# RWKV stage of a six-stage kernel: straight-line order over both pairs, plain FP32 matmuls, folded shift

## Chip, cores and metric

One core of a Trainium2 chip runs the whole program in one launch. The metric is the device time of one execution in microseconds (us). Engines are named as in the profile: PE (TensorE), DVE (VectorE), ACT (ScalarE), POOL (GpSimd), SP (the queue that issues the DMAs).

## What is computed

Six stages follow one another over x, 8 sequences of 256 tokens with 128 channels: a mixture-of-experts layer (`ffn0`), RWKV time mix and channel mix (`rwkv`), `ffn0` again, a second mixture of experts (`ffn1`), a state-space layer (`mamba`), `ffn1` again. The change is in the second stage, with a small edit in the first:

```python
y = layernorm(x)                      # the layer's input; z = layernorm(y)*g1 + b1
k, v, r = split(z @ W_tm, 3)
k = k*tmk + y_prev*(1-tmk)            # y_prev: y shifted by one token; v and r alike, r through a sigmoid
# log-sum-exp stabilised recurrence over the 256 tokens, per channel (time_decay w, time_first u)
y2 = y + r * wkv(w, u, k, v)
xn = layernorm(y2)*g2 + b2
kk = (xn @ W_cm)*cmk4 + y2_prev*(1-cmk4)
out = y2 + sigmoid(xn*cmr + y2_prev*(1-cmr)) * (square(relu(kk)) @ W_cp)
x = x + out
```

## The kernel before

The tokens are cut into four blocks of 512 (`NBLK`, `BLK`: two sequences each, `NS`). `rwkv_phase` (L607) writes one instruction list per engine; the lists meet only at semaphores. A loop `Fori(0, NBLK // 2)` runs over two pairs of blocks; inside it each step is issued for `h = 0` and `h = 1`, the two blocks of the pair, and the second pair starts when the first is done.

PE: `turn_ln` (L682) transposes the normalised tokens, `kvr` (through `three_pass`, L98 to L100) multiplies by W_tm, `turn_x2` (L695) and `turn_ln2` (L701) transpose for the second layer norm, `channel` multiplies by W_cm (`grow`) and W_cp (`shrink`), `turn_out` (L731) goes back to tokens. Each product takes three passes over operands split into a high and a low fp32r part. ACT copies out of PSUM, makes high parts (L761, L797, L814), multiplies the shifted tokens (`mixes`, L767), and takes Exp, Ln and Tanh (L772 to L806). DVE normalises (L855, L856, L957), makes low parts (L862, L963, L985), mixes (L869), runs the three scans of the recurrence (L876, L886, L910) with the elementwise steps between them up to `add_x` (L936) and `wrap_x` (L941), takes shift and square of the channel mix (L974, L980) and adds into x (L999). POOL takes the powers of the layer norms (L1078 to L1105), three subtractions per block (L1089, L1093, L1097) and low parts of the squares (L1112).

The weights of the stage are loaded and split during the first stage: `rw_set.load` sits in the SP queue between the fourth and fifth gate row of block 0 (`rows`, L569, which issues the gate rows that POOL's `weigh`, L503, waits for), as 3 weight loads (L71) and 11 vector loads (L74). `SPLIT_SLOTS` gives the places of the nine splits, three of them for this stage. A stage starts when every engine has left the stage before it.

Of the kernel before, what the change touches and what calls it, by code (L numbers as in the profile page):

```python
# [606 lines left out]
def rwkv_phase(nc, counts, spare, sb, ps, x, xt, consts, w, v):  # L607
# [9 lines left out]
    T1 = SEQ + 1  # L617
    c = counts
    credit = {"r_out": 1}
    for name, k in credit.items():  # L620
        c[name].base += k
    with ExitStack() as ctx:
        def tiles(name, shape, dt=F32):
            return [ctx.enter_context(sb(f"rw_{name}{h}", shape, dt)) for h in range(2)]
# [1372 lines left out]
```

## Time and profile before

| | us |
|---|---|
| median of 3 runs (lowest to highest) | 842.56 (840.31 to 845.16) |
| the profiled execution | 841.33 |
| its span, first to last instruction | 839.6 |
| RWKV stage in it, first DVE instruction to the end of the last | 151.5 |
| mean granted TensorE clock (share of 2.4 GHz) | 0.897 |

The rows below come from that one execution. In a timeline row the first number is the start and the second the time from the first start to the last end of the merged instructions; a record of an instruction contains some 0.08 to 0.17 us that overlap the next one, so where instructions follow each other the distance of two starts is the price of one.

### The profile page before, as it was taken

Reading aid. Unit: us, or ns where it says so; the run is one execution under the profiler, and the core shown is the slowest. Engines: PE = TensorE matmul, PEld = TensorE weight load, DVE = VectorE, ACT = ScalarE, POOL = GpSimd, SP = SyncE. Lnnn points to the kernel's source line nnn. Section 1 sums busy time; section 2 is a strip of 40 time slices with the busy share of each in tenths; the row PEclk is TensorE's granted clock in tenths of the full one; section 3 lists DMA queues with packets and bytes.
Section 4 is the critical chain, followed back from the end, with each engine's and each line's share of the span. In section 5 each row is a group of like instructions: output and inputs, shape, how many; then the busy total and the mean of one; then the engine's idle time right before and its main releaser. Section 6 shows DMA issues by size and latency. Waiting matters only on the chain. (4 is left out here: it accounts for less than half of the span.)

```text
span 839.6 us, 12507 instructions
## 1 busy us (share of the span) xinstructions
PE 673.5 (80%) x3968; PEld 511.7 (61%) x3968; DVE 609.9 (73%) x1353; ACT 419.5 (50%) x739; POOL 360.5 (43%) x421
## 2 busy tenths in 40 slices
PE   0889983136406699999999967699999997699997
PEld 0667762124304367777777847577777775477785
DVE  3778765889788787888987775745565655688785
ACT  2546652532543255555555545545555553455554
POOL 1457786414135266664563552412222210265455
PEclk9999995659657799999999997679999998799999
DMA  5234620000000032331322210000000000132222
GB/s 144 87 124 150 189 66 0 1 0 0 0 0 0 0 121 84 101 102 63 89 79 63 87 26 0 1 1 2 3 0 0 0 0 2 41 107 69 80 88 73
DMA packets 32322, 42.87 MB, mean 51 GB/s; under 512 B 5136, under 2 KB 14992, under 8 KB 32272
## 3 DMA queue, kind: packets, MB, share of 16 engines
q1 hardware_dynamic: 32272, 42.26, 16.5%
q8 instruction: 24, 0.39, 0.2%
q14 instruction: 26, 0.21, 0.1%
HBM read 40.94 MB, written 1.31 MB: 50 GB/s over the span
## 5 line engine op out<-in xcount | busy, mean ns | idle before, releaser
L503 POOL TENSOR_TENSOR p_prod<-p_p,p_gate_row 128x512 f32<-128x512 f32 x128 | 201.8, 1585 | 139.5 <-DVE p_p L389 89.3
L303 ACT ACTIVATE p_sil<-p_ps_a 128x512 f32<-128x512 f32 x176 | 105.4, 599 | 142.3 <-PE p_ps_a L100 139.2
L394 DVE TENSOR_TENSOR p_hlo<-p_prod,p_hhi 128x512 fp32r<-128x512 f32 x176 | 150.7, 857 | 1.7 <-ACT p_hhi L312 1.4
L389 DVE TENSOR_TENSOR p_p<-p_sil,p_ps_b 128x512 f32<-128x512 f32 x128 | 87.4, 682 | 63.1 <-ACT p_sil L303 53.5
L312 ACT CAST p_hhi<-p_prod 128x512 fp32r<-128x512 f32 x176 | 108.0, 614 | 19.6 <-POOL p_prod L503 19.6
L98 PE MATMUL p_ps_acc<-p_hhi,w_downhi 128*128 128x512 f32 x176 | 71.3, 405 | 4.1 <-DVE p_hlo L394 4.0
L98 PE MATMUL p_ps_a<-xt_hi,w_uphi 128*128 128x512 f32 x176 | 74.6, 424 | 0.0
L98 PE MATMUL p_ps_b<-xt_hi,w_uphi 128*128 128x512 f32 x176 | 71.0, 403 | 0.4 <-DVE p_prod L389 0.4
L100 PE MATMUL p_ps_a<-xt_hi,w_uplo 128*128 128x512 f32 x176 | 70.3, 400 | 0.0
L100 PE MATMUL p_ps_b<-xt_hi,w_uplo 128*128 128x512 f32 x176 | 70.3, 399 | 0.0
L99 PE MATMUL p_ps_a<-xt_lo,w_uphi 128*128 128x512 f32 x176 | 70.2, 399 | 0.0
L99 PE MATMUL p_ps_b<-xt_lo,w_uphi 128*128 128x512 f32 x176 | 70.2, 399 | 0.0
L100 PE MATMUL p_ps_acc<-p_hhi,w_downlo 128*128 128x512 f32 x176 | 69.5, 395 | 0.0
L99 PE MATMUL p_ps_acc<-p_hlo,w_downhi 128*128 128x512 f32 x176 | 69.4, 394 | 0.0
L1549 DVE TENSOR_TENSOR mb_sm<-mb_sm,mb_c 128x512 f32<-128x512 f32 x64 | 43.7, 688 | 31.9 <-ACT mb_off L1438 23.0
L1288 PE MATMUL mb_c<-mb_bc 64*128 64x128 f32 (+1 forms) x512 | 61.7, 362 | 0.5 <-ACT mb_bc L1420 0.5
L1556 DVE SCALAR_TENSOR_TENSOR mb_sm<-mb_d,mb_later 128x512 f32<-128x512 f32 x64 | 41.2, 685 | 27.0 <-PE mb_d L1263 27.0
L1420 ACT COPY mb_bc<-mb_c 128x1024 f32<-128x1024 f32 x32 | 32.3, 1011 | 53.5 <-PE mb_c L100 53.5
L1691 POOL TENSOR_TENSOR mb_mv<-mb_widehi,mb_own 128x512 fp32r<-128x512 f32 x16 | 16.5, 1051 | 88.7 <-PE mb_d L1263 67.7
L1288 PEld LDWEIGHTS mb_c<-mb_bc 64*128 64x128 f32 x512 | 40.8, 195 | 21.1 <-issue 18.5
L1435 ACT ACTIVATE mb_sm<-mb_sm 128x512 f32<-128x512 f32 x64 | 40.4, 632 | 18.7 <-DVE mb_sm L1556 16.8
L695 PE MATMUL rw_ba<-ident,rw_x 128*128 128x128 f32 x16 | 3.9, 428 | 53.8 <-DVE rw_x L936 53.8
(328 smaller groups left out, 1519.6 us busy)
## 6 DMA issues: line engine op xcount, KB each, us to landing
p_gate_row<-gate_rows SPq DMA_DIRECT2D x128, 256.0 KB, 3.3
w_rawbuf<-in_L_ffn_fc_w_dram SPq DMA_DIRECT2D x3, 512.0 KB, 6.2
w_rawbuf<-in_L_ffn_w_dram SPq DMA_DIRECT2D x3, 512.0 KB, 6.0
out_dram<-x SPq DMA_DIRECT2D x4, 256.0 KB, 3.8
w_rawbuf<-in_L_ffn_shared_w_dram SPq DMA_DIRECT2D x3, 256.0 KB, 5.0
mb_xraw<-in_L_attn_W_B_dram SPq DMA_DIRECT2D x1, 512.0 KB, 4.9
mb_xraw<-in_L_attn_W_C_dram SPq DMA_DIRECT2D x1, 512.0 KB, 5.0
gate_rows<-p_gates_t SPq DMA_DIRECT2D x16, 16.0 KB, 1.4
```

Of the source, the lines that this page charges most:

```text
L98: pe.matmul(out, weights[0], moving[0], start=start, stop=False)
L99: pe.matmul(out, weights[0], moving[1], start=False, stop=False)
L100: return pe.matmul(out, weights[1], moving[0], start=False, stop=stop)
L303: nc.scalar.activation(sil[:, u % 2], ps_a[:, u % 2], ACT.Silu).then_inc(c["sil"].sem, 1)
L312: nc.scalar.copy(hhi[:, u % R], prod[:, u % R]).then_inc(c["hhi"].sem, 1)
L389: nc.vector.tensor_tensor(dst, sil[:, u % 2], ps_b[:, u % 2], ALU.mult).then_inc(c["p1"].sem, 1)
L394: nc.vector.tensor_tensor(hlo[:, u % R], prod[:, u % R], hhi[:, u % R].bitcast(F32), ALU.subtract).then_inc(c["hlo"].sem, 1)
L503: G.tensor_tensor(prod[:, u % R], p1[:, u % 2], gate_row[:, e % ROWS], ALU.mult).then_inc(c["prod"].sem, 1)
L1288: last = pe.matmul(half(q, t, more)[:, k, 0:SEQ - t * P], bc[h][state, r, j, bass.ts(t, P)], bc[h][state, 2 + r, j, t * P:SEQ], start=True ...
L1435: A(sm[q % 2][t][:], sm[q % 2][t][:], ACT.Exp).then_inc(c["m_E"].sem, 1)
L1549: V.tensor_tensor(sm[q % 2][t][:], sm[q % 2][t][:], half(q, t, more)[:, :, 0:P], ALU.mult).then_inc(c["m_read"].sem, 1)
L1556: V.scalar_tensor_tensor(out=sm[q % 2][t][:], in0=ps_d[t][:], scalar=0.0, in1=later[:].unsqueeze(1).broadcast_to([P, 4, P]), op0=ALU.min, ...
```

## The change

The stage is written again, without loops. The first pair (blocks 0, 1) runs its time mix; then the second pair's time mix (blocks 2, 3) is issued between the steps of the first pair's channel mix on all engines; the second pair's channel mix comes last. Weights and activations stay unsplit: every product is one `pe.matmul` on F32 operands in place of three fp32r passes, so high and low parts are no longer made. The vectors tmk, tmv, tmr, cmk are multiplied into the weights once, and the shifted token is added in PSUM by a second matmul with a diagonal matrix (`diag`), for k, v, r of all blocks and for the channel mix of blocks 0 and 1 (`FOLDED = 8` of 16 banks); there ACT takes the positive part (`positive`) and DVE multiplies. For blocks 2 and 3 `shift` and `square` stay on DVE. The recurrence works on the gap between running maximum and key (`gam`), its positive and negative part (`parts`), with one scan over both sequences of a block; POOL no longer takes part in it. The layer-norm applications move from DVE to ACT (`tokens`, `tokens2`, 8 and 4 instructions a block), the residual is added by matmul in `turn_out`. The first stage loses the three splits and gains four broadcast loads (`tmrow` x3, `cmrow`) in the same place of the SP queue.

In the diff below, calls that stand on lines of their own in the file are put on shared lines.

```diff
-    SPLIT_SLOTS = {(1, 6): 0, (1, 7): 1, (1, 8): 2, (2, 6): 3, (2, 7): 4, (3, 5): 5, (3, 6): 6, (3, 7): 7, (3, 8): 8}
+    SPLIT_SLOTS = {(2, 6): 0, (2, 7): 1, (3, 5): 2, (3, 6): 3, (3, 7): 4, (3, 8): 5}
...
+    GROWN, FOLDED = 4, 8
...
+mixed = [ctx.enter_context(ps(f"rw_m{k}", [P, BLK], F32)) for k in range(5)]
+grown = [ctx.enter_context(ps(f"rw_g{k}", [P, BLK], F32)) for k in range(3)]
...
+    def mix(m, q, bank):
+        h = m % 2
+        pe.matmul(bank[:], w["tm"][:, q], zf[h][:], start=True, stop=False)
+        return pe.matmul(seqs(bank[:]), diag[:, q], prev(y0[h]), start=False, stop=True)
...
+    def mix_rec(m):
+        if m:
+            pe.wait_ge(c["r_tr"].sem, c["r_tr"].at(m))
+        mix(m, 2, mixed[4]).then_inc(c["r_r"].sem, 1)
...
+    def grow(m, j):
+        n = GROWN * m + j
+        pe.wait_ge(c["r_zf2"].sem, c["r_zf2"].at(m + 1))
+        if n % 8 == 0:
+            pe.wait_ge(c["r_tok2"].sem, c["r_tok2"].at(m + 2))
+        elif n % 8 == 1:
+            pe.wait_ge(c["r_zf2"].sem, c["r_zf2"].at(m + 2))
+        elif n < FOLDED:
+            pe.wait_ge(c["r_sq"].sem, c["r_sq"].at(n - 1))
+        else:
+            pe.wait_ge(c["r_kx"].sem, c["r_kx"].at(n - 1))
+        bank = kk_bank(n)
+        if n < FOLDED:
+            pe.wait_ge(c["r_wrap"].sem, c["r_wrap"].at(m + 1))
+            pe.matmul(bank[:], w["cm"][:, j], zf2[m % 2][:], start=True, stop=False)
+            pe.matmul(seqs(bank[:]), diag[:, 3], prev(x2[m % 2]), start=False, stop=True).then_inc(c["r_kk"].sem, 1)
+        else:
+            pe.matmul(bank[:], w["cm"][:, j], zf2[m % 2][:], start=True, stop=True).then_inc(c["r_kk"].sem, 1)
...
+    def shrink(m, j):
+        n = GROWN * m + j
+        pe.wait_ge(c["r_sq"].sem, c["r_sq"].at(n + 1))
+        if j == 0 and m:
+            pe.wait_ge(c["r_gate"].sem, c["r_gate"].at(m))
+        pe.matmul(grown[2][:], w["cp"][:, j], sq[n % 2][:], start=j == 0, stop=j == GROWN - 1).then_inc(c["r_vv"].sem, 1)
...
+    def turn_out(m):
+        h = m % 2
+        pe.wait_ge(c["r_gate"].sem, c["r_gate"].at(m + 1))
...
+            part = mixed[4][:, bass.ts(j, P)]
+            pe.matmul(part, x2[h][:, b, 1 + s * P:1 + (s + 1) * P], ident[:], start=True, stop=False)
+            last = pe.matmul(part, tg[h][:, bass.ts(j, P)], half_ident[:], start=False, stop=True)
...
+    turn_in(0); turn_in(1); mix_key(0); mix_key(1); mix_val(0); mix_rec(0); mix_val(1); mix_rec(1);
+    turn_x2(0); turn_x2(1); turn_in(2); turn_in(3); turn_z2(0); turn_z2(1); mix_key(2); mix_key(3);
+    grow(0, 0); grow(0, 1); mix_val(2); shrink(0, 0); grow(0, 2); mix_rec(2); shrink(0, 1); grow(0, 3);
+    mix_val(3); shrink(0, 2); grow(1, 0); mix_rec(3); shrink(0, 3); grow(1, 1); shrink(1, 0); grow(1, 2);
+    turn_out(0); shrink(1, 1); grow(1, 3); shrink(1, 2); shrink(1, 3); turn_out(1); turn_x2(2);
+    turn_x2(3); turn_z2(2); turn_z2(3); grow(2, 0); grow(2, 1); shrink(2, 0); grow(2, 2); shrink(2, 1);
+    grow(2, 3); shrink(2, 2); grow(3, 0); shrink(2, 3); grow(3, 1); shrink(3, 0); grow(3, 2); turn_out(2);
+    shrink(3, 1); grow(3, 3); shrink(3, 2); shrink(3, 3); turn_out(3);
...
+    def tokens(m):
+        h = m % 2
+        act.wait_ge(c["r_rs"].sem, c["r_rs"].at(m // 2 + 1))
+        if m >= 2:
+            act.wait_ge(c["r_tt"].sem, c["r_tt"].at(m - 1))
+        for dst, scale, bias in ((ytok, 1, 5), (ztok, 4, 6)):
+            for j in range(BT):
+                t = m * BT + j
+                last = A(dst[h][:, j], x[:, t], ACT.Identity, bias=rs1[:, bias, t:t + 1], scale=rs1[:, scale, t:t + 1])
+        last.then_inc(c["r_tok"].sem, 1)
...
+    def decays(m):
+        h = m % 2
+        act.wait_ge(c["r_low"].sem, c["r_low"].at(m + 1))
+        A(t1[h][:], t1[h][:], ACT.Exp)
+        A(t2[h][:], t2[h][:], ACT.Exp, scale=-1.0).then_inc(c["r_d"].sem, 1)
+    def logs(m):
+        h = m % 2
+        act.wait_ge(c["r_S"].sem, c["r_S"].at(m + 1))
+        A(sums[h][:, 1:1 + BLK], sums[h][:, 1:1 + BLK], ACT.Ln).then_inc(c["r_ln"].sem, 1)
...
+    def factors(m):
+        h = m % 2
+        act.wait_ge(c["r_low2"].sem, c["r_low2"].at(m + 1))
+        A(t1[h][:], t1[h][:], ACT.Exp)
+        A(t2[h][:], t2[h][:], ACT.Exp, scale=-1.0).then_inc(c["r_e"].sem, 1)
+        A(th[h][:], gam[h][:], ACT.Tanh, bias=v["nuwh"], scale=0.5).then_inc(c["r_th"].sem, 1)
...
+    def receive(m):
+        h = m % 2
+        A(rg[h][:], mixed[4][:], ACT.Tanh, scale=0.5).then_inc(c["r_tr"].sem, 1)
...
+    def shifted(m):
+        h = m % 2
+        act.wait_ge(c["r_wrap"].sem, c["r_wrap"].at(m + 1))
+        if m >= 2:
+            act.wait_ge(c["r_gate"].sem, c["r_gate"].at(m - 1))
+            A(seqs(xpk[h][:]), prev(x2[h]), ACT.Copy, scale=v["omck"])
+        A(seqs(xpr[h][:]), prev(x2[h]), ACT.Copy, scale=v["omcr"]).then_inc(c["r_xp"].sem, 1)
...
+    def tokens2(m):
+        h = m % 2
+        act.wait_ge(c["r_rs2"].sem, c["r_rs2"].at(m + 1))
+        for j in range(BT):
+            last = A(z2tok[h][:, j], grown[h][:, bass.ts(j, P)], ACT.Identity, bias=rs[h][:, 2, j:j + 1],
+                     scale=rs[h][:, 1, j:j + 1])
+        last.then_inc(c["r_tok2"].sem, 1)
...
+    def positive(n):
+        act.wait_ge(c["r_kk"].sem, c["r_kk"].at(n + 1))
+        if n >= 2:
+            act.wait_ge(c["r_sq"].sem, c["r_sq"].at(n - 1))
+        A(kx[n % 2][:], kk_bank(n)[:], ACT.Relu).then_inc(c["r_kx"].sem, 1)
...
+    tokens(0); tokens(1); take_in(0); take_in(1); act.wait_ge(c["r_vec"].sem, c["r_vec"].at(1));
+    decays(0); decays(1); receive(0); receive(1); logs(0); logs(1); tokens(2); tokens(3); factors(0);
+    factors(1); shifted(0); shifted(1); tokens2(0); tokens2(1); take_in(2); take_in(3); take_z2(0);
+    take_z2(1); positive(0); decays(2); positive(1); receive2(0); decays(3); positive(2); receive2(1);
+    positive(3); receive(2); logs(2); positive(4); receive(3); logs(3); positive(5); factors(2);
+    positive(6); factors(3); positive(7); shifted(2); shifted(3); tokens2(2); tokens2(3); take_z2(2);
+    take_z2(3); receive2(2); receive2(3);
...
+    def running_max(m):
+        h = m % 2
                 for b in range(NS):
+            last = V.tensor_tensor_scan(mx[h][:, b, 1:T1], v["w"].broadcast_to([P, SEQ]),
+                                        seqs(key_bank(m)[:])[:, b], LOW, ALU.add, ALU.max)
...
+    def lead(m):
+        h = m % 2
+        V.scalar_tensor_tensor(out=seqs(gam[h][:]), in0=prev(mx[h]), scalar=v["w"], in1=seqs(key_bank(m)[:]),
+                               op0=ALU.add, op1=ALU.subtract).then_inc(c["r_g"].sem, 1)
+    def parts(m, of, done):
+        h = m % 2
+        dve.wait_ge(c[of].sem, c[of].at(m + 1))
+        V.tensor_scalar(t1[h][:], gam[h][:], 0.0, None, ALU.min)
+        V.tensor_scalar(t2[h][:], gam[h][:], 0.0, None, ALU.max).then_inc(c[done].sem, 1)
...
+    def total(m):
+        h = m % 2
+        V.tensor_tensor_scan(sums[h][:, 1:1 + BLK], t1[h][:], t2[h][:], 0.0, ALU.mult, ALU.add).then_inc(c["r_S"].sem, 1)
+    def lead2(m):
+        h = m % 2
+        V.tensor_tensor(gam[h][:], gam[h][:], sums[h][:, 0:BLK], ALU.add).then_inc(c["r_g2"].sem, 1)
...
+    def shift(n):
+        dve.wait_ge(c["r_kk"].sem, c["r_kk"].at(n + 1))
+        V.tensor_tensor(kx[n % 2][:], kk_bank(n)[:], xpk[n // GROWN % 2][:], ALU.add).then_inc(c["r_kx"].sem, 1)
...
+    def square(n):
+        dve.wait_ge(c["r_kx"].sem, c["r_kx"].at(n + 1))
+        if n >= 2:
+            dve.wait_ge(c["r_vv"].sem, c["r_vv"].at(n - 1))
+        if n < FOLDED:
+            V.tensor_tensor(sq[n % 2][:], kk_bank(n)[:], kx[n % 2][:], ALU.mult).then_inc(c["r_sq"].sem, 1)
+        else:
+            V.scalar_tensor_tensor(out=sq[n % 2][:], in0=kx[n % 2][:], scalar=0.0, in1=kx[n % 2][:], op0=ALU.max,
+                                   op1=ALU.mult).then_inc(c["r_sq"].sem, 1)
...
+    def gated(m):
+        h = m % 2
+        dve.wait_ge(c["r_vv"].sem, c["r_vv"].at(GROWN * (m + 1)))
+        V.scalar_tensor_tensor(out=tg[h][:], in0=xpr[h][:], scalar=1.0, in1=grown[2][:], op0=ALU.add,
+                               op1=ALU.mult).then_inc(c["r_gate"].sem, 1)
...
+    for q, om in enumerate(("omk", "omv", "omr", "omck")):
+        V.tensor_scalar(diag[:, q], ident[:], v[om], None, ALU.mult)
+    V.tensor_scalar(half_ident[:], ident[:], 0.5, None, ALU.mult)
+    V.tensor_tensor(w["cm"][:], w["cm"][:], w["cmrow"][:].broadcast_to([P, GROWN, P]), ALU.mult)
+    V.tensor_tensor(w["tm"][:], w["tm"][:], w["tmrow"][:], ALU.mult).then_inc(c["r_prep"].sem, 1)
...
+    measure(0); measure(1); moments(0); moments(1);
...
+    measure(2); measure(3); moments(2); moments(3); running_max(0); running_max(1); lead(0); lead(1);
+    parts(0, "r_g", "r_low"); parts(1, "r_g", "r_low"); total(0); total(1); lead2(0); lead2(1);
+    parts(0, "r_g2", "r_low2"); parts(1, "r_g2", "r_low2"); numerator(0); numerator(1); numerators(0);
+    numerators(1); apart(0); apart(1); blend(0); blend(1); output(0); output(1); received(0); received(1);
+    residual(0); residual(1); wrap(0); wrap(1); measure2(0); measure2(1); moments2(0); moments2(1);
+    running_max(2); running_max(3); lead(2); lead(3); gate_in(0); parts(2, "r_g", "r_low"); gate_in(1);
+    parts(3, "r_g", "r_low"); square(0); total(2); square(1); total(3); square(2); lead2(2); square(3);
+    lead2(3); parts(2, "r_g2", "r_low2"); parts(3, "r_g2", "r_low2"); square(4); numerator(2); gated(0);
+    numerator(3); square(5); numerators(2); square(6); numerators(3); add_out(0); apart(2); square(7);
+    apart(3); blend(2); blend(3); output(2); output(3); gated(1); received(2); received(3); add_out(1);
+    residual(2); residual(3); wrap(2); wrap(3); measure2(2); measure2(3); moments2(2); moments2(3);
+    gate_in(2); gate_in(3); shift(8); shift(9); square(8); square(9); shift(10); square(10); shift(11);
+    square(11); shift(12); square(12); shift(13); square(13); gated(2); shift(14); square(14); add_out(2);
+    shift(15); square(15); gated(3); add_out(3);
...
+    def scale2(m):
+        G.tensor_scalar(r[:, 0], var, LN_EPS, None, ALU.add).then_inc(c["r_c3"].sem, 1)
+        pool.wait_ge(c["r_c3"].sem, c["r_c3"].at(3 * m + 1))
+        G.tensor_tensor(r[:, 1], r[:, 0], half[:, 0:BT], ALU.pow).then_inc(c["r_c3"].sem, 1)
+        pool.wait_ge(c["r_c3"].sem, c["r_c3"].at(3 * m + 2))
+        G.tensor_tensor(r[:, 2], r[:, 1], mean, ALU.mult).then_inc(c["r_c3"].sem, 1)
+        pool.wait_ge(c["r_c3"].sem, c["r_c3"].at(3 * m + 3))
+        G.tensor_scalar(r[:, 2], r[:, 2], -1.0, None, ALU.mult).then_inc(c["r_rs2"].sem, 1)
...
-rw = {n: [owned(rwkv_scope)(f"rw_{n}{s}", [P, k, P], F32R) for s in ("hi", "lo")]
+rw = {n: owned(rwkv_scope)(f"rw_{n}", [P, k, P], F32) for n, k in (("tm", 3), ("cm", 4), ("cp", 4), ("tmrow", 3), ("cmrow", 1))}
+for q, n in enumerate(("tmk", "tmv", "tmr")):
+    vectors.append((rw["tmrow"][:, q], a["L0_attn_" + n].rearrange("q r p -> q (r p)").broadcast_to([P, P])))
+vectors.append((rw["cmrow"][:, 0], a["L0_attn_cmk"].rearrange("q r p -> q (r p)").broadcast_to([P, P])))
+], vectors, raws=[rw[n][:] for n in ("tm", "cm", "cp")])
...
-                   splits=(rw_set, w1_set) if k == 0 else (),
+                   splits=(w1_set,) if k == 0 else (),
```

## Rows read from the trace of the kernel before

**Rows 1.** Busy time by stretch: from:to, length, busy time of each engine (count), clock, DMA
```profile
core 0: us, PE busy (x) PEld busy (x) DVE busy (x) ACT busy (x) POOL busy (x), PEclk, DMA share, GB/s
...
127.90:279.60 151.70, 61.69 (x212) 43.00 (x212) 124.52 (x264) 63.29 (x98) 54.64 (x52) 0.66 0.00 0
```

**Rows 2.** Waits from 128 to 280: who waited for whom, us in total, times, longest
```profile
PE rw_ba L695 <- DVE rw_x L936: 53.8, 2, 26.9
```

**Rows 3.** Timeline of DVE: start, us, engine, line, instruction, count, idle before
```profile
127.98 0.40 DVE L1002 TENSOR_SCALAR rw_vec<-rw_vec 128x1 f32<-128x1 f32 x5 [1.52 <-PEq L164]
...
177.72 0.28 DVE L941 COPY rw_x<-rw_x 128x2 f32<-128x2 f32 x2
...
278.83 0.69 DVE L999 TENSOR_TENSOR x<-rw_b,x 128x512 f32 x1
```

**Rows 4.** Timeline of PE, the key, value and receptance products of the first pair
```profile
144.05 0.79 PE L98 MATMUL rw_ba<-xt_hi,rw_tmhi 128*128 x1 [0.34 <-DVE xt_lo L862]
144.63 0.63 PE L99 MATMUL rw_ba<-xt_lo,rw_tmhi 128*128 x1
145.06 0.63 PE L100 MATMUL rw_ba<-xt_hi,rw_tmlo 128*128 x1
...
148.32 0.40 PE L99 MATMUL rw_ba<-xt_lo,rw_tmhi 128*128 x1
148.55 0.40 PE L100 MATMUL rw_ba<-xt_hi,rw_tmlo 128*128 x1
```

**Rows 5.** Plain FP32 products of the state-space stage: page's groups, then PE timeline
```profile
L1288 PE MATMUL mb_c<-mb_bc 64*128 64x128 f32 (+1 forms) x512 | 61.7, 362 | 0.5 <-ACT mb_bc L1420 0.5
...
561.42 1.13 PE L1288 MATMUL mb_c<-mb_bc 64*128 64x256 f32 x8
562.49 0.65 PE L1311 MATMUL mb_pyt<-mb_sm,mb_xp 128*32 128x128 f32 x16
562.95 0.40 PE L1311 MATMUL mb_pyt<-mb_off,mb_xd 128*32 128x128 f32 x8
```

**Rows 6.** Timeline of SP, POOL and PE around the weight loads of the first stage
```profile
39.11 0.43 SPq L74 DMA_DIRECT2D rw_vec<-in_L_attn_cmk_dram  x1
39.58 1.68 SPq L74 DMA_DIRECT2D rw_vec<-in_L_attn_cmr_dram  x1
...
44.55 1.26 POOL L503 TENSOR_TENSOR p_prod<-p_p,p_gate_row 128x512 f32<-128x512 f32 x1 [3.56 <-DMA p_gate_row<-gate_rows]
...
47.43 0.29 PE L250 MATMUL p_ps_t<-ident,p_gates 128*32 128x128 f32 x1 [3.03 <-POOL p_gates L521]
```

**Rows 7.** Groups of ACT instructions by shape: busy us, mean ns, idle before
```profile
L778 ACT ACT_TABLE_LOAD x2 | 2.6, 1283 | 0.0
L782 ACT ACT_TABLE_LOAD x2 | 2.6, 1283 | 0.0
L758 ACT ACTIVATE rw_zf<-rw_b,rw_vec 128x512 f32<-128x512 f32 x2 | 1.6, 794 | 0.0
L1454 ACT COPY mb_stage<-mb_c 128x32 f32<-128x32 f32 x8 | 1.5, 191 | 0.0
...
L756 ACT COPY rw_y<-rw_b 128x512 f32<-128x512 f32 x2 | 1.2, 587 | 19.8 <-PE rw_b L682 19.8
```

**Rows 8.** Groups of DVE instructions by shape
```profile
L980 DVE SCALAR_TENSOR_TENSOR rw_t<-rw_xpv 128x512 f32<-128x512 f32 x8 | 9.6, 1235 | 0.0
...
L886 DVE TENSOR_TENSOR_SCAN rw_t<-rw_t 128x256 f32<-128x256 f32 x8 | 4.8, 663 | 0.0
...
L915 DVE TENSOR_TENSOR rw_t<-rw_aa,rw_val 128x512 f32<-128x512 f32 x4 | 2.5, 669 | 0.0
...
L1519 DVE TENSOR_SCALAR mb_cut<-mb_grid 128x256 f32<-128x256 f32 x1 | 0.3, 294 | 0.0
```

**Rows 9.** Timeline of POOL, the scale of the second layer norm of block 0
```profile
180.02 0.23 POOL L1103 TENSOR_SCALAR rw_rs<-rw_mom 128x4 f32<-128x4 f32 x1 [10.52 <-DVE rw_mom L951]
180.34 1.04 POOL L1105 TENSOR_TENSOR rw_rs<-rw_rs,minus_half 128x4 f32<-128x4 f32 x1
```

More of the change, by code:

```diff
@@ new lines, in _ @@
+            take_in(3)
+            take_z2(0)
+            take_z2(1)
+            positive(0)
+            decays(2)
+            positive(1)
+            receive2(0)
+            decays(3)
+            positive(2)
+            receive2(1)
+            positive(3)
+            receive(2)
+            logs(2)
+            positive(4)
+            receive(3)
+            logs(3)
+            positive(5)
+            factors(2)
+            positive(6)
+            factors(3)
+            positive(7)
@@ L837, in _ @@
+            shifted(2)
+            shifted(3)
+            tokens2(2)
+            tokens2(3)
+            take_z2(2)
+            take_z2(3)
+            receive2(2)
+            receive2(3)
         @block.vector
@@ new lines, in _ @@
+            lead(0)
+            lead(1)
+            parts(0, "r_g", "r_low")
+            parts(1, "r_g", "r_low")
+            total(0)
+            total(1)
+            lead2(0)
+            lead2(1)
+            parts(0, "r_g2", "r_low2")
+            parts(1, "r_g2", "r_low2")
+            numerator(0)
+            numerator(1)
+            numerators(0)
+            numerators(1)
+            apart(0)
+            apart(1)
+            blend(0)
+            blend(1)
+            output(0)
@@ new lines, in _ @@
+            total(2)
+            square(1)
+            total(3)
+            square(2)
+            lead2(2)
+            square(3)
+            lead2(3)
+            parts(2, "r_g2", "r_low2")
+            parts(3, "r_g2", "r_low2")
+            square(4)
+            numerator(2)
+            gated(0)
+            numerator(3)
+            square(5)
+            numerators(2)
+            square(6)
+            numerators(3)
+            add_out(0)
+            apart(2)
+            square(7)
@@ new lines, in _ @@
+            apart(3)
+            blend(2)
+            blend(3)
+            output(2)
+            output(3)
+            gated(1)
+            received(2)
+            received(3)
+            add_out(1)
+            residual(2)
+            residual(3)
+            wrap(2)
+            wrap(3)
+            measure2(2)
+            measure2(3)
+            moments2(2)
+            moments2(3)
+            gate_in(2)
+            gate_in(3)
+            shift(8)
+            shift(9)
+            square(8)
```

684 lines of the change are left out of this document (292 added, 392 removed).

## The prediction

> **What bounds the kernel now.** I first took the busy times by stretch [rows 1]: in the stage's 151.7 us DVE is busy 124.5, PE 61.7, ACT 63.3, POOL 54.6; no engine is full, and PE's granted clock averages 0.66, so it spends much of the stage at 1.2 GHz. Then the waits [rows 2]: PE stands still 53.8 us in all for the end of the recurrence, twice. The stage is therefore a chain that runs through DVE, with PE idle in the recurrence and DVE slowed in the channel mix. Last the DVE timeline [rows 3]: the stage begins at 127.98, the first pair's recurrence is over at 177.7 and the last addition ends at 279.5. Those three times are what the new schedule is laid against. Everything after 279.5 depends only on x and moves with it.
>
> **Prices.** A pair of starts gives what one instruction holds its engine. An fp32r pass of 512 columns costs 0.43 us at 1.2 GHz and 0.23 at 2.4 [rows 4]; the three passes of a product 1.28 or 0.70. A plain F32 call over the full array is nowhere in the trace. The state-space stage has partial ones, each shown as two records (512 for 256 calls) [rows 5]: four calls of 64 rows and 256 columns take 1.07 us. One at a time that is 0.27 each, 0.54 for 512 columns; two at a time, one in either half of the rows, it is 1.07. Eight calls of 32 output columns take 0.46 for 128 columns each: four at a time that makes 0.92 for 512. The two groups fit each other only if partial calls overlap, so I take 0.87 at 2.4 GHz and 1.74 at 1.2, and keep 0.54 and 1.07 as ends. A rule of the Trainium skill bears on this: FP8 and Floating Point Precision, TensorE Precision Notes, says that true FP32 makes four passes through the array; by it a call is an estimated 4 x 512 columns / 2.4 GHz = 0.85, and the total below would be 1.0 us lower. No run here shows it yet.
>
> DVE, 512 elements: 0.6 (the record of 0.67 less the overlap) [rows 8], 0.65 with PSUM and a scalar; a 256-element scan 0.59, so a 512-element scan 1.15. `parts` has single-source instructions; 256 elements take 0.29, 512 at most twice that, and I take 0.35 each. ACT, 512 elements: 0.5 [rows 7]; a 128-element one with scale and bias per partition lies between 0.19 (32 elements, none) and 0.79 (512, both): the slope of the two copies, 0.83 ns an element, gives 0.27 for 128; scale and bias add up to 0.2, the overlap takes 0.1; I take 0.33, ends 0.2 and 0.4. A table load is 1.3 [rows 7]. `scale2` has the 0.3 and 1.04 of [rows 9] and two more small steps of 0.3: 1.95.
>
> **The first stage.** Four more loads at 0.475 us an issue (the distance of the starts at L74 [rows 6]) put the fifth gate row 1.9 us later. That row is what POOL waits 3.56 for, and PE 3.03 for POOL's gates; PE is full after it, so nothing gives this back: +1.9 (1.5 to 2.5). The removed splits cost nothing where PE was full, and gain nothing.
>
> **First pair, to the end of its recurrence.** Eight tiles of statistics, not sixteen, come first: 2.4. POOL's powers 3.9: 134.3. `tokens(0)`, `tokens(1)`, 16 x 0.33: 139.6. Eight transposes at 1.2 GHz, 1.9: 141.5. Both keys, 4 calls at the low clock: 7.0 less 0.2 overlap, 148.3. Value and receptance, 8 calls at the high clock: 155.3; DVE's maxima and the first scans fit beside them. Tanh, the Ln table, two Ln: 2.9, 158.2. Now the instructions that were moved: `tokens(2)` and `tokens(3)`, 16 on ACT, stand ahead of `factors(0)`, and DVE waits behind them: 5.3. Then the Exp table 1.3 and the Exps of both blocks, 2.65: 167.45. `numerator(1)` 0.6, two scans 2.3, ten steps of 0.6: 176.4. That is 1.4 before the old 177.8. What the shift and the mixing save DVE here is spent on PE and on ACT.
>
> **Between.** Wrap and statistics 2.3, two `scale2` chains one after the other 3.9, `tokens2(1)` 1.4 and `take_in(2)` 1.3: 185.4, when the second pair's key product starts. ACT, in order, holds that back.
>
> **First channel mix with second recurrence.** PE has 28 calls up to `grow(1, 1)`: 24.4, some 2.5 more for the first microseconds at 1.2 GHz (the clock rose 4 us after PE became dense in [rows 4]), and 0.8 for `square(0)`: 213.1. Then a ring: `receive(3)`, the Ln table, `logs(3)`, `lead2(3)`, `parts` twice, `square(4)`, and `numerator(2)`, `gated(0)`, for which `shrink(1, 0)` waits. Counted from the third receptance at 210.5 it is 0.6+1.3+0.5+0.65+1.4+0.6, and with the Exp table behind `positive(5)` 217.4. Two products, `positive(6)`, `factors(3)`: 221.6; DVE then has 6.6 up to `apart(3)`, 2.4 blend and output, 1.9 `gated(1)` and receptance, and waits for `turn_out(1)`, eight 128-column calls at an estimated 0.25 (by their columns 0.22): 235.2 for the last residual, where the old second recurrence ended at 249.3.
>
> **Last channel mix.** The layer norm again 7.6, a transpose and `take_z2` 1.7: products from 243.8. Three at 1.2 GHz and the first `shift` and squares: 250.3. Thirteen calls 11.3, one of them slow 0.9, `turn_out(2)` 2.0, the wait of `shrink(3, 0)` for `gated(2)` behind `square(13)` 1.9, the last square 0.5: 266.9. `gated(3)`, `turn_out(3)`, `add_out(3)` 3.5: 270.4. POOL no longer runs beside DVE, so the squares cost 0.6 and not the 1.2 of L980 [rows 8].
>
> **Sum.** The stage ends at 270.4 against 279.5: -9.1; with +1.9 it is -7.2. The profiled execution's 841.33 becomes 834.1. It lay 1.2 under the median of the runs, so I say 835.4.
>
> A second rule of the Trainium skill is weighed here: ScalarE: Activation LUTs, Table sets: the hidden batching unit, says that one set holds both ln and exp, so that ln then exp needs one load. The rows show a load at L778 and another at L782 in every pass [rows 7]: the trace disagrees for this program. By the page the two Exp loads on the chain would go, 2.6 us: 832.8.
>
> **Rivals.** A: plain calls are near 0.54. Then the first keys come 2.6 and the first logarithms 4.7 earlier, the 28 calls lose about 9 of which the DVE ring keeps 3, the last mix loses 4: 15 in all, 820. For it: the rows of L1288 read one at a time. Against: L1311 would then have to overlap and L1288 not. B, the one that ends slower: the clock stays at 1.2 GHz where I count it high. PE waits between its calls in the ring and in the last channel mix, each wait for one DVE step. A low call costs 0.87 more, so 9 further calls eat the 7.2; 15 of the 29 behind `grow(1, 1)` give +13, 847. For it: 0.66 on average today. Against: PE's work grows from 31 us of passes (132 x 0.23) to 56 us of calls (64 x 0.87), so it has fewer gaps. C: the call is at its upper end, 1.07: 16 low-clock equivalents in the first pair +3, 28 +6, 20 +4: +13, 848. D, that the second pair isn't hidden at all, would need PE's order to be held by something I don't see; it is in the tails.
>
> **Chances.** My forecast 0.55, with its own range 829 to 843 from the ACT price (48 instructions on the chain, 0.07 each: 3.4), the loads and the DVE steps; A 0.18; B 0.15; C 0.12. The range that holds 8 of 10 reaches to all centres: 820 to 848. A measurement of this kernel can tell about 0.5% (4.2 us) from no change: faster than 838.3 are 0.7 of the forecast and A, 0.56; within, the rest of the forecast and a third of B and C, 0.26; slower 0.18.
>
> **What would show it.** Right: PE almost full for 25 us or more after about 185, two calls of a bank 1.75 us apart in starts; first recurrence over near 176; a load-caused PE wait near 5 us at 44; end of stage near 272. Wrong if calls of 512 columns start 0.54 or 1.07 apart, if the clock column shows 0.5 in the ring or the last mix, or if ACT's token instructions cost over 0.4.

## The result, and the profile after

The changed kernel takes 846.36 us (median; 844.48 to 848.65) against 842.37 of the kernel before on the same chip: a ratio of 1.0058, 95% interval 1.0044 to 1.0072. It is slower by 0.6%, where I had said 835.4 and gave "slower" 0.18. The time lies inside the range. The profiled execution took 847.92 us with a span of 846.0 (before 841.33 and 839.6, so a little above its median where the one of before lay a little below).

| stretch, us | before | after | predicted |
|---|---|---|---|
| start to the first DVE instruction of the stage | 127.98 | 133.53 | 129.9 |
| the RWKV stage, to the end of its last addition | 151.5 | 153.3 | 142.4 |
| of it, to the end of the first pair's recurrence | 49.8 | 53.2 | 48.4 |
| of it, to the end of the second pair's recurrence | 121.4 | 116.5 | 107.2 |
| after the stage | 560.1 | 559.2 | 560.1 |

So the 6.4 us between the two spans are +5.5 in the first stage, +1.8 in the stage that was rewritten, -0.9 behind it. Two things went wrong: the first stage lost 5.5 us where the four loads were priced at 1.9, and the rewritten stage gained nothing.

First the sum of the stage, the view and the columns of [rows 1], in the kernel after:

```profile
core 0: us, PE busy (x) PEld busy (x) DVE busy (x) ACT busy (x) POOL busy (x), PEclk, DMA share, GB/s
133.50:286.90 153.40, 91.29 (x256) 47.48 (x256) 75.16 (x188) 61.55 (x117) 15.94 (x32) 0.74 0.00 0
```

DVE has 49 us less to do than in [rows 1], PE 30 more, and no engine is full: a chain again, now one that hops between ACT, PE and DVE. PE's clock averages 0.74, so it is at 1.2 GHz for much of the stage.

The first stage: timeline of SP's queue, then of POOL, then of PE, at the place of [rows 6].

```profile
41.28 1.16 SPq L74 DMA_DIRECT2D rw_tmrow<-in_L_attn_tmk_dram  x1
...
43.90 1.85 SPq L569 DMA_DIRECT2D p_gate_row<-gate_rows  x4
```

```profile
47.89 1.26 POOL L503 TENSOR_TENSOR p_prod<-p_p,p_gate_row 128x512 f32<-128x512 f32 x1 [6.03 <-DMA p_gate_row<-gate_rows]
```

```profile
50.76 0.39 PE L250 MATMUL p_ps_t<-ident,p_gates 128*32 128x128 f32 x1 [5.47 <-POOL p_gates L521]
50.81 0.77 PE L98 MATMUL p_ps_a<-xt_hi,w_uphi 128*128 128x512 f32 x1
51.38 0.63 PE L99 MATMUL p_ps_a<-xt_lo,w_uphi 128*128 128x512 f32 x1
51.81 0.63 PE L100 MATMUL p_ps_a<-xt_hi,w_uplo 128*128 128x512 f32 x1
...
55.95 0.39 PE L98 MATMUL p_ps_b<-xt_hi,w_uphi 128*128 128x512 f32 x1
56.18 0.40 PE L99 MATMUL p_ps_b<-xt_lo,w_uphi 128*128 128x512 f32 x1
```

PE waits 5.47 us where it waited 3.03: 2.4 us more. But look at the distance of the starts behind the wait: 0.43 us a pass up to 55.65, then 0.23 from 55.95 on. The clock is at 1.2 GHz behind the longer wait, and the twelve passes there cost 2.3 us more. In the kernel before, the passes behind the wait of 3.03 are 0.23 apart:

```profile
47.79 0.39 PE L99 MATMUL p_ps_a<-xt_lo,w_uphi 128*128 128x512 f32 x1
48.02 0.40 PE L100 MATMUL p_ps_a<-xt_hi,w_uplo 128*128 128x512 f32 x1
```

Together that is 4.7 of the 5.5. The rest isn't of the loads: PE was 0.9 us late already at 44 us, because its clock had risen at 28.5 us here and at 25.4 in the kernel before. That place varies between executions of the same instructions. The transposes of L232 behind it begin at 30.15 us in the kernel before, at 30.83 in a later run with the same code up to there, and at 31.28 here.

The first pair: timeline of ACT, to be read beside DVE's lines behind it.

```profile
140.84 1.65 ACT L826 ACTIVATE rw_ytok<-x,rw_rs_all 128x128 f32<-128x128 f32 x4 [10.70 <-POOL rw_rs_all L1251]
142.39 1.63 ACT L826 ACTIVATE rw_ztok<-x,rw_rs_all 128x128 f32<-128x128 f32 x4
...
157.08 1.28 ACT L841 ACT_TABLE_LOAD   x1 [6.60 <-DVE rw_t L987]
...
164.44 0.60 ACT L861 ACTIVATE rw_rg<-rw_m 128x512 f32<-128x512 f32 x1 [3.40 <-PE rw_m L678]
165.06 1.28 ACT L847 ACT_TABLE_LOAD   x1
166.35 1.15 ACT L847 ACTIVATE rw_sums<-rw_sums 128x512 f32<-128x512 f32 x2
167.41 1.63 ACT L826 ACTIVATE rw_ytok<-x,rw_rs_all 128x128 f32<-128x128 f32 x4
...
173.68 1.28 ACT L852 ACT_TABLE_LOAD   x1
174.97 0.63 ACT L852 ACTIVATE rw_t<-rw_t 128x512 f32<-128x512 f32 x1
```

```profile
167.02 1.29 DVE L997 TENSOR_TENSOR rw_gam<-rw_gam,rw_sums 128x512 f32<-128x512 f32 x2 [5.12 <-ACT rw_sums L847]
...
176.15 0.69 DVE L1003 TENSOR_TENSOR rw_t<-rw_t,rw_m 128x512 f32<-128x512 f32 x1 [6.50 <-ACT rw_t L853]
```

And PE's product for the second receptance:

```profile
161.10 1.60 PE L677 MATMUL rw_m<-rw_zf,rw_tm 128*128 128x512 f32 x2 [2.21 <-ACT rw_rg L861]
```

DVE stands still 5.12 us for the logarithms and 6.50 for the factors. Most of both waits goes to work that DVE doesn't need yet. Before the first, ACT stands at `receive(1)`, which waits for a PE product that itself waits 2.21 us for ACT's `receive(0)`, since the receptances of both blocks share the bank `mixed[4]`. Before the second, ACT does the 16 `tokens` instructions of the second pair.

The ring and what follows: timeline of PE, a record pair being one F32 call.

```profile
221.98 1.02 PE L728 MATMUL rw_g<-rw_x,rw_diag 128*128 128x512 f32 x2
227.61 2.04 PE L737 MATMUL rw_g<-rw_sq,rw_cp 128*128 128x512 f32 x2 [4.61 <-DVE rw_tg L1090]
229.45 1.91 PE L727 MATMUL rw_g<-rw_zf,rw_cm 128*128 128x512 f32 x2
231.16 1.91 PE L728 MATMUL rw_g<-rw_x,rw_diag 128*128 128x512 f32 x2
232.86 0.59 PE L748 MATMUL rw_m<-ident,rw_x 128*128 128x128 f32 x2
...
244.33 0.79 PE L748 MATMUL rw_m<-ident,rw_x 128*128 128x128 f32 x2 [2.47 <-DVE rw_tg L1090]
...
256.28 1.12 PE L710 MATMUL rw_g<-ident,rw_z2tok 128*128 128x128 f32 x4 [4.82 <-ACT rw_z2tok L877]
```

The wait of 4.61 is the 4.3 that the prediction has for the ring: the chain of ACT and DVE steps whose end `shrink(1, 0)` waits for. Behind it a call takes 1.71 us (229.45 to 231.16), not 0.86, and `turn_out(1)` at 244.33 and the transposes at 256.28 are at the low clock again.

### The profile page after: what moved, and what is told of

Read it like the earlier page. It is cut to its first block and busy times, and to the rows that moved or that the text cites. A ratio compares the mean times of both kernels' runs of the same rounds, so it can differ in the third digit from the quotient of the medians.

```text
span 846.0 us, 12359 instructions
## 1 busy us (share of the span) xinstructions
PE 704.9 (83%) x4012; PEld 518.2 (61%) x4012; DVE 559.0 (66%) x1277; ACT 415.4 (49%) x755; POOL 317.0 (37%) x398
## 5 line engine op out<-in xcount | busy, mean ns | idle before, releaser
L1429 PEld LDWEIGHTS mb_c<-mb_bc 64*128 64x128 f32 x512 | 39.9, 190 | 20.6 <-issue 18.1
L507 POOL TENSOR_SCALAR norm_veps<-norm_moments 128x4 f32<-128x4 f32 x16 | 3.7, 229 | 118.8 <-DVE norm_moments L405 118.5
```

What stands on the lines that cost most here:

```text
L1429: last = pe.matmul(half(q, t, more)[:, k, 0:SEQ - t * P], bc[h][state, r, j, bass.ts(t, P)], bc[h][state, 2 + r, j, t * P:SEQ], start=True ...
```

## Experiments

Twelve runs, in three groups: the loads, the order inside the rewritten stage, and the clock. A ratio is to the kernel before on the same chip; to compare it with the kernel after, set it beside 1.0058. "Stage" is its length in the profiled execution, from the first DVE instruction to the end of the last addition, 153.3 in the kernel after. The stages behind it have the same code in all fourteen kernels and still took 556.0 to 561.4 us in the profiled executions, so a single one says where a wait lies, and the timed runs say what an edit is worth.

**The four loads moved.**

```diff
+        late, vectors = vectors[-4:], vectors[:-4]
...
+        def load_next(sp):
+            w1_set.load(sp, slice(0, 3))
+            for dst, source in late:
+                sp.dma_start(dst, source).then_inc(counts["rw_raw"].sem, 16)
...
-                           loads=(rw_set.load, lambda sp: w1_set.load(sp, slice(0, 3)), load_rest) if k == 0 else (),
+                           loads=(rw_set.load, load_next, load_rest) if k == 0 else (),
```

> The kernel after, with its four broadcast loads taken out of the place between the fourth and fifth gate row and issued behind the second block's gate rows, where the queue stands idle. Theory 'loads and clock': the four loads alone lengthened the PE wait at 44 us from 3.0 to 5.5 us, and the longer wait cost the clock (12 passes at 0.43 instead of 0.23 us, 2.2 us). Then the wait is 3.0 again, the clock stays at 2.4 GHz behind it, the stage ends 4.6 us sooner: about 841.8. Rival 'splits': the first stage got longer because POOL, ACT and DVE no longer do the three splits and the order of POOL's work is another; then the wait stays over 5 us and the time at 846.4.

Measured 844.45 us, 1.0014 (0.9994 to 1.0034): 0.4% less than the kernel after, some 3.7 us by the ratios and 1.9 by the medians. The wait shrank, to 3.46 where 3.0 was expected, yet the clock is low behind it all the same, for nine passes and not twelve:

```profile
48.56 0.28 PE L250 MATMUL p_ps_t<-ident,p_gates 128*32 128x128 f32 x1 [3.46 <-POOL p_gates L521]
48.61 0.58 PE L98 MATMUL p_ps_a<-xt_hi,w_uphi 128*128 128x512 f32 x1
48.98 0.63 PE L99 MATMUL p_ps_a<-xt_lo,w_uphi 128*128 128x512 f32 x1
```

The stage starts at 130.66, 2.9 us sooner. "Splits" is out as the main cause, since the wait follows the loads. The clock part of the first theory failed here.

**The same four loads in the kernel before.**

```diff
+        spare_rows = owned(raw_scope)("rw_spare_rows", [P, 4, P], F32)
+        for q, n in enumerate(("tmk", "tmv", "tmr", "cmk")):
+            vectors.append((spare_rows[:, q], a["L0_attn_" + n].rearrange("q r p -> q (r p)").broadcast_to([P, P])))
```

> The kernel before with the four broadcast loads of the kernel after added in the same place of the queue, into a tile that nothing reads. Theory 'wait and clock': the wait of PE at 44 us grows from 3.0 to 5.0 us or more and the clock falls in it, as it did in the kernel after: 1.9 and 1.5 to 2.2 us, 846. Rival 'wait alone', the step of the prediction: 1.9, 844.3. Rival 'not the loads': 842.4.

Measured 844.12 us, 1.0021 (1.0007 to 1.0035): +1.8 us, which by the timed runs is "wait alone". The profiled execution, the longest of its twelve at 847.25, has a wait of 5.34, the clock low behind it for nine passes, and the stage beginning at 132.62 instead of 127.98.

```profile
50.28 0.40 PE L250 MATMUL p_ps_t<-ident,p_gates 128*32 128x128 f32 x1 [5.34 <-POOL p_gates L521]
...
50.90 0.63 PE L99 MATMUL p_ps_a<-xt_lo,w_uphi 128*128 128x512 f32 x1
51.32 0.63 PE L100 MATMUL p_ps_a<-xt_hi,w_uplo 128*128 128x512 f32 x1
```

Of these 4.6 us the loads account for 4.2, 2.3 of wait and 1.9 of slow passes; for the rest PE was late already. The timed runs leave room for 0.6 to 3.0, so on average the loads cost less than these two profiled executions differ by, and 3.6 (the 846 of "wait and clock") is outside. It may be that the kernel before, too, has a low clock behind its 3.0 us wait in some executions. No trace shows one, so that stays open. What the traces do show: all six profiled executions with the four loads in this place (this one, the kernel after and four of the runs below) have a wait of 4.90 to 5.47 and the low clock behind it.

**All loads ahead of the first gate rows**, in the kernel after and in the kernel before.

```diff
-                rows(n, loads[0] if loads and n == 0 else None)
+                if loads and n == 0:
+                    loads[0](sp)
+                rows(n)
```

> The kernel after, with all 18 loads of the stage issued before the first block's gate rows, in the time in which the queue waits for the first gates (9 to 31 us). Theory: the fifth gate row is issued 9.4 us sooner, PE's wait at 44 us goes altogether, 3.0 + 2.4 + 2.2 = 7.6 us: about 838.8. Rival 'start': the 704 KB then compete with the loads of the first weights, PE starts later by up to 2 us and POOL is what PE waits for at 44 anyway: 842 to 844.

> The kernel before, with its 14 loads issued before the first gate rows in the same way. Theory: only its PE wait of 3.0 us goes, and the clock has nothing to give back: 839.4, ratio 0.9964. Rival 'start': as long as before, 842.4. If it gains as much as the kernel after gains by the same edit, the extra loss of the kernel after was not in the loads.

Measured 838.58 us, 0.9954 (0.9935 to 0.9973) and 838.70, 0.9959 (0.9936 to 0.9982). Against their own originals this is 1.03% or 8.8 us for the kernel after and 0.41% or 3.5 us for the kernel before. PE's wait is 1.47 and 1.43 us, the clock stays up, and "start" is out: PE begins at 20.01 and 20.00, against 20.03 in both kernels without the edit.

```profile
45.96 0.28 PE L250 MATMUL p_ps_t<-ident,p_gates 128*32 128x128 f32 x1 [1.47 <-POOL p_gates L521]
```

The rest of the wait is for POOL, not for a load. With the loads out of the way both kernels take the same time within their intervals, so the rewritten stage as it stands gains nothing. In the two profiled executions it is 152.0 long against 150.4, about the 1.8 longer that it was with the loads in place. How the 0.6% (4.9 us) by which the change loses divides between the loads and the stage isn't settled: the four loads are 1.8 us in the kernel before, 3.7 in the kernel after, and 5.3 by the difference of these two edits.

**ACT's order in the first pair.**

```diff
             receive(0)
-            receive(1)
             logs(0)
             logs(1)
-            tokens(2)
-            tokens(3)
             factors(0)
             factors(1)
+            receive(1)
+            tokens(2)
+            tokens(3)
```

> The kernel after with ACT's order alone changed in the first pair: logs and factors of both blocks stand before receive(1), tokens(2) and tokens(3). Theory 'the order of ACT holds the recurrence': Ln table at 161.0, logs by 163.5, numerator(0) at 167.5 instead of 176.15, first recurrence over 8.6 us sooner and the rest of the stage with it: about 837.8. Rival 'given back': the recurrence ends sooner by as much, but the second pair's products then wait for something else (the ring is set by DVE and ACT, not by when it begins), and the stage ends only some 4 us sooner: 842.

Measured 835.60 us, 0.9918 (0.9887 to 0.9948): 1.4% less than the kernel after. The recurrence is over 43.2 us into the stage instead of 53.2 (-10.0, 8.6 expected), and the stage is 143.1 long, 10.2 shorter: all of it arrives, and "given back" is out. The first theory is right, its size a little low, since `receive(1)` had also held the logarithms (DVE's waits at the two lines shown are now 1.12 and 0.54):

```profile
161.45 1.29 DVE L997 TENSOR_TENSOR rw_gam<-rw_gam,rw_sums 128x512 f32<-128x512 f32 x2 [1.12 <-ACT rw_sums L847]
...
164.63 0.69 DVE L1003 TENSOR_TENSOR rw_t<-rw_t,rw_m 128x512 f32<-128x512 f32 x1 [0.54 <-ACT rw_t L853]
```

**The ring.**

```diff
             positive(4)
+            logs(3)
             receive(3)
-            logs(3)
             positive(5)
...
             square(4)
+            gated(0)
             numerator(2)
-            gated(0)
             numerator(3)
```

> The kernel after with two pairs of instructions exchanged in the ring of the first channel mix: DVE does gated(0) ahead of numerator(2), ACT does logs(3) ahead of receive(3) (one table load of Tanh and one of Ln less, 2.6 us). Theory 'the ring is held by ACT's tables and by the order': logs(3) at 219.4 instead of 222.6, square(4) at 222.1 instead of 225.2, gated(0) at 222.9 instead of 226.8; PE's wait of 4.6 us ends near 0.7, the clock then stays at 2.4 GHz for shrink(1, 0) and grow(1, 2) (2.6 us): 6.5 us in all, 839.9. Rival 'given back': the second recurrence waits for factors(2), whose turn on ACT moves less than the ring, and PE's gaps stay cold: 2 to 3 us, 843.5.

Measured 839.27 us, 0.9968 (0.9943 to 0.9993): 0.9% less than the kernel after; the stage is 145.9, 7.4 shorter (6.5 expected). PE's wait in the ring has all but gone, and with it the fall of the clock:

```profile
220.46 1.10 PE L737 MATMUL rw_g<-rw_sq,rw_cp 128*128 128x512 f32 x2 [0.27 <-DVE rw_tg L1090]
221.39 1.02 PE L727 MATMUL rw_g<-rw_zf,rw_cm 128*128 128x512 f32 x2
```

Two exchanges pay twice: 4.3 us of wait and 2.6 of slow calls. `turn_out(1)`, behind a wait of 2.47, is at the low clock as before.

**The channel mix of the first pair unfolded** (`FOLDED = 0`): `shift` and `square` on DVE as for the second pair, no diagonal matmul, no `positive`.

```diff
-    GROWN, FOLDED = 4, 8
+    GROWN, FOLDED = 4, 0
...
-            positive(0)
...
+            shift(0)
             square(0)
```

> The kernel after with the channel mix of the first pair as that of the second (FOLDED = 0): no diagonal matmul in its eight banks, the shifted token added and the positive part taken on DVE, ACT's eight positive() left out. Theory 'PE is what the dense stretch waits for': eight calls of 0.86 us, six of them ahead of the ring, and ACT no longer stands at positive() before logs(2): 6.9 us and some of the ring, 838. Rival 'DVE': its eight additions of 0.6 us lie ahead of lead2 and the squares in one order, 4.8 us, and give most of it back: 844.

Measured 841.38 us, 0.9986 (0.9956 to 1.0016): 0.7% less than the kernel after, between the two theories; the stage is 149.9, 3.4 shorter. The calls are gone from the dense stretch, and waits have come for part of them, 3.21 us for the first square and 5.59 in the ring, each with calls at 1.2 GHz behind it:

```profile
207.57 1.12 PE L737 MATMUL rw_g<-rw_sq,rw_cp 128*128 128x512 f32 x2 [3.21 <-DVE rw_sq L1073]
...
227.14 2.05 PE L737 MATMUL rw_g<-rw_sq,rw_cp 128*128 128x512 f32 x2 [5.59 <-DVE rw_tg L1082]
```

So this part of the change costs time: by the prices of the prediction, folding puts 6.9 us on PE to take 4.8 off DVE, in a stretch where PE is fuller than DVE (31.6 us busy of 40.6 against 18.1, in the view by stretch below).

**The edits together**, first the three (loads early, ACT's order, the ring), then with `FOLDED = 0`, then with DVE's order changed at the end of the second recurrence.

> Three edits of the kernel after together: all loads before the first gate rows, logs and factors of the first pair ahead of receive(1), tokens(2), tokens(3) on ACT, the two exchanges in the ring. Theory: they lie in three places one behind the other on one chain and add up: 7.8 and 10.8 us as measured alone, 6.5 expected, 821. Rival 'shared': a gain in one place takes a wait of the next (the second pair's products begin sooner, and then wait for POOL or for ACT), the sum is some 5 us less: 826.

> The same three edits with FOLDED = 0. Theory 'PE': with the ring shorter PE is the bound of the first channel mix more than before, and eight calls less give 6.9 us against e7_all: 814. Rival 'DVE': with the ring's waits gone DVE has no idle time left in which to hide its eight additions, and it is within 1 us of e7_all, or slower.

```diff
+            gated(1)
             output(2)
             output(3)
-            gated(1)
             received(2)
             received(3)
-            add_out(1)
             residual(2)
+            add_out(1)
```

> e8_all_unfold with DVE's order changed at the end of the second recurrence: gated(1) behind blend(3) instead of behind output(3), residual(2) ahead of add_out(1). Theory: turn_out(1) starts 1.2 us sooner and residual(2) no longer waits for it: residual(3) 2.4 us sooner, 817.4. Rival: the chain runs through turn_out(1) and add_out(1) whatever stands between, 1.2 us, 818.6.

Measured 822.57 us, 0.9759 (0.9740 to 0.9778); 819.81, 0.9725 (0.9702 to 0.9747); 817.97, 0.9709 (0.9685 to 0.9733). The three edits add up to 3.0% against the kernel after, where their single gains of 1.0, 1.4 and 0.9% make 3.3: they lie one behind the other, as the first theory said. The same comparison shows what the rewritten stage is worth once it is in order: with the loads early in both, 0.9759 against 0.9959 of the kernel before, 2.0% less, the stage 135.1 long against 150.4. Unfolding gives 0.3% more (2.8 us by the medians of one chip), again between its theories. The last edit gives 1.8 us by the medians, which the intervals don't separate from none.

**The clock.** Matmuls that compute nothing, in PE's waits of the kernel after (below) and of the version just above (9 in the first place, none in the second).

```diff
+            def warm(n, bank, moving):
+                for _ in range(n):
+                    pe.matmul(bank[:], ident[:], moving[:], start=True, stop=True)
...
             mix_rec(1)
+            warm(20, grown[2], zf[1])
             turn_x2(0)
...
             grow(1, 1)
+            pe.wait_ge(c["r_g"].sem, c["r_g"].at(3))
+            warm(4, mixed[0], zf2[1])
             shrink(1, 0)
...
             shrink(1, 3)
+            warm(2, grown[1], zf2[1])
             turn_out(1)
+            warm(1, grown[1], zf2[1])
             turn_x2(2)
             turn_x2(3)
+            warm(5, grown[2], zf2[1])
             turn_z2(2)
```

> The kernel after with 32 matmuls that compute nothing, into banks that are free at that time, in PE's waits: 20 in the first recurrence, 4 ahead of shrink(1, 0), 2 ahead of turn_out(1), 1 ahead of turn_x2(2), 5 ahead of turn_z2(2). Theory 'clock': the calls behind those waits run at 2.4 GHz. By the rows of the kernel after this gives back 1.8 us in the transposes and 1.7 in the first products of the second pair, 2.6 behind the ring, 1.9 + 0.9 in turn_out(1) and turn_x2, some 2 in the last channel mix: 9 to 11 us, 836. Rival 'in the way': the work behind the waits is released by DVE and ACT, whose pace the clock does not change, and a matmul in flight holds the real one up: within 3 us of the kernel after, 843 to 849.

> e11_best with such matmuls, 9 in the first recurrence and 2, 1 and 5 around turn_out(1) and turn_x2. Theory 'clock': 6 us less than e11_best, 811.5. Rival 'in the way': as long as e11_best or longer.

Measured 838.52 us, 0.9960 (0.9944 to 0.9977), and 814.17, 0.9677 (0.9647 to 0.9707). The kernel after gets 1.0%, 8.2 us, shorter by having 32 matmuls more. Its stage by stretch (first recurrence, dense part, ring to the end of the second recurrence, last channel mix), first of the kernel after, then with the added matmuls:

```profile
133.50:187.00 53.50, 17.84 (x44) 9.18 (x45) 26.87 (x86) 26.78 (x56) 9.15 (x16) 0.63 0.00 0
187.00:227.60 40.60, 31.56 (x86) 15.62 (x85) 18.13 (x43) 23.77 (x41) 3.41 (x8) 0.88 0.00 0
227.60:250.30 22.70, 16.82 (x52) 10.14 (x53) 12.80 (x21) 2.99 (x6) 0.00 (x0) 0.73 0.00 1
250.30:286.90 36.60, 25.07 (x78) 12.54 (x76) 17.35 (x38) 8.01 (x16) 3.38 (x8) 0.77 0.00 0
```

```profile
132.10:186.00 53.90, 35.47 (x86) 17.40 (x87) 26.92 (x87) 27.17 (x56) 9.16 (x16) 0.78 0.00 0
186.00:225.90 39.90, 35.02 (x92) 17.34 (x90) 18.09 (x43) 23.40 (x41) 3.42 (x8) 0.90 0.00 0
225.90:243.80 17.90, 14.39 (x57) 7.92 (x58) 12.39 (x19) 2.84 (x5) 0.00 (x0) 1.00 0.01 1
243.80:277.60 33.80, 26.61 (x89) 13.14 (x87) 16.98 (x41) 8.17 (x16) 3.40 (x8) 0.95 0.00 0
```

The clock column tells where it worked: 0.73 became 1.00 and the third stretch lost 4.8 us; 0.77 became 0.95 and the fourth lost 2.8. In the third, `shrink(1, 0)` now waits 1.17 behind the added calls. Behind the first recurrence it hardly worked and gained 0.7: 20 calls left 4.53 us of wait ahead of `turn_x2(0)`, and the transposes there run at 1.2 GHz as before.

```profile
184.80 1.97 PE L701 MATMUL rw_g<-ident,rw_x 128*128 128x128 f32 x8 [4.53 <-DVE rw_x L1050]
...
225.95 1.10 PE L737 MATMUL rw_g<-rw_sq,rw_cp 128*128 128x512 f32 x2 [1.17 <-DVE rw_tg L1100]
226.89 1.02 PE L727 MATMUL rw_g<-rw_zf,rw_cm 128*128 128x512 f32 x2
```

"In the way" is out. In the faster version the same gives 0.3% (intervals overlap; 3.8 us by the medians of one chip), where I expected 6. That fewer waits are left there to fill may be why; no run tests it.

The kernel that takes 814.17 us beats the kernel before by 3.2% (2.9 to 3.5).

## Why the prediction was wrong, point by point

The step that failed is the price of PE's work behind a wait. The sum takes PE's passes and calls at 2.4 GHz right behind waits, two of which it had worked out itself, and the runs show them at 1.2. The forecast was 7.2 us less, the two spans differ by 6.4 more, so 13.6 us are to be explained: 6.7 are slow passes and calls behind three waits (2.3, 2.6 and 1.8), 2.0 a wait for a shared bank that the sum doesn't have, 2.8 terms that were too small, 0.9 the late start of PE in this execution, and the rest small differences both ways. That the time still lies in the range is luck in part: the range reaches up to 848 for rival C, which is wrong, and for B, which was given 0.15.

- **Bound by a chain, not by an engine.** Right, before and after. The gains of the two edits of order came through in full: 10.0 us of the recurrence are 10.2 of the stage, and 7.3 at the end of the second recurrence are 7.4.
- **The price of a plain F32 call.** Right. The trace shows pairs of records 0.86 us apart at 2.4 GHz (221.13 to 221.98) and 1.71 at 1.2 (229.45 to 231.16), against 0.87 and 1.74. Rivals A and C, which hung on it, are out. The Trainium skill, FP8 and Floating Point Precision, TensorE Precision Notes, has four passes for true FP32, by which a call is an estimated 0.85. The trace agrees, with 0.86.
- **The first stage, +1.9; measured +5.5 in the profiled execution.** The failing step, for the first time. The wait grew by 2.4, near my upper end of 2.5. What I left out is that the clock can be low behind the longer wait, and that a pass then costs 0.43 and not 0.23: 2.3 us. "PE is full after it, so nothing gives this back" was true, and incomplete. By the timed runs the same loads are only 1.8 (0.6 to 3.0) in the kernel before, so there the +1.9 holds on average; in the kernel after they are 3.7 by one experiment.
- **First pair, 48.4 to the end of the recurrence; measured 53.2.** Mis-sized terms make about 3 of the 4.8: the powers one more microsecond (7.3 against 6.3 after the start), a `tokens` instruction 0.385 us and not 0.33 (32 of them, 1.8). A missed wait makes the rest, 2.0: `mix_rec(1)` waits 2.21 us for `receive(0)` because of the one bank `mixed[4]`, and ACT's `logs` stand behind `receive(1)`. `receive(0)` itself comes at 160.47, behind four Exps and their table load (157.08 to 160.5), while the sum has the first Tanh right behind PE's products. That `tokens(2)` and `tokens(3)` stand on the chain was in the sum, as 5.3 us; that they could be moved off it wasn't seen. The experiment on ACT's order shows the price of both together, 10.0.
- **The dense stretch, 28 calls.** Right: from the second pair's key product to `shrink(1, 0)` 31.4 us, predicted 32.0, and the ring's wait 4.61, predicted 4.3.
- **From the ring to the last residual, 17.8; measured 22.4.** The same failing step again. I took three calls at the high clock right behind a wait of 4.3 us that I had myself worked out, and `turn_out(1)` too, which stands behind a wait of 2.47. They ran at 1.2 GHz: 2.6 us and 1.8 more. Filled waits gave 4.8 us back in this stretch.
- **Last channel mix.** 36.8 from the end of the recurrence, predicted 35.2. Here I had allowed for the low clock behind the layer norm, for three calls; it lasted for most of four, and held for the transposes ahead of them. The sum also has a slip: 235.2, 7.6 and 1.7 make 244.5, not 243.8.
- **Rival B**, the clock at 1.2 GHz behind `grow(1, 1)`, 847, had the right mechanism, and that its total is nearly the measured 846.4 is luck. The calls at the low clock there are about 7 and not 15, and the other half of the loss lies in the first stage and in the first pair, where B had nothing. Its 847 also leaves out the 1.2 between the profiled execution and the median; its terms give 848.4. The argument against it, that PE has fewer gaps with 56 us of calls, was the error: PE is busier, 91.3 us against 61.7, but single waits of 2.5 to 4.8 us were still there, ahead of the calls on the chain.
- **The table loads.** The Trainium skill, ScalarE: Activation LUTs, Table sets: the hidden batching unit, has one set for ln and exp. This trace disagrees as the one of before did: 1.28 us at each change from Exp or Tanh to Ln and back. Exp and Tanh follow each other with none, as in the table of sets of the Trainium skill's same section. A load can stand on either side of a wait. At 157.08 it comes behind 6.60 us of idle ACT and so lies on the chain; in the kernel before one comes first and ACT waits after it:

```profile
159.46 1.28 ACT L782 ACT_TABLE_LOAD   x1
163.24 0.72 ACT L782 ACTIVATE rw_t<-rw_t,rw_vec 128x512 f32<-128x512 f32 x1 [2.50 <-DVE rw_t L900]
```

What decides this, no run tests.

## What to carry to other kernels

When an engine's work is moved onto another engine that runs in order, write out that engine's order and ask of every instruction ahead of the one on the chain whether it is needed now: here three moved lines were worth 1.4%, while the whole rewriting without them gained nothing. A wait of TensorE can have two prices, its length and the clock behind it. In these traces the work was at 1.2 GHz behind waits of 2.47, 3.46, 4.61 and 4.90 to 5.47 us, and at 2.4 behind waits of 2.20 and 3.03. So a sum should carry both prices for waits of this size, the second as a range. A shorter wait or fill work in it can give both back. Loads go to where their queue is idle, not to where the last version had them: here that was 0.4% for one kernel and 1.0% for the other.

## What the runs showed of the hardware that I had not expected

- Matmuls that compute nothing shorten a kernel: 32 of them, 1.0%, with the granted clock over the stage at 0.88 instead of 0.74.
- The clock was low behind a wait of 3.46 us in one run and not behind one of 3.03 us at the same place of another. In the kernel after it was low behind a wait of 2.47 (`turn_out(1)` at 244.33) and not behind one of 2.20:

```profile
275.19 1.10 PE L737 MATMUL rw_g<-rw_sq,rw_cp 128*128 128x512 f32 x2 [2.20 <-DVE rw_tg L1090]
276.12 1.02 PE L730 MATMUL rw_g<-rw_zf,rw_cm 128*128 128x512 f32 x2
```

- Two kernels that differ by four loads of 64 KB differ by 1.8 us in the timed runs (1.2 by the medians) and by 4.6 at the start of the stage in the profiled executions, of which one was the longest of its twelve and the other 1.2 under its median: two single profiles can overstate what a wait costs.
